# Fillers and a semaphore wait moved around the state rows on TensorE, in a block of mixer, experts and attention on 8 cores

## The chip, the cores and the metric

The kernel runs on the 8 NeuronCores of one Trainium2 chip. Each core works for itself: core 2b + h makes half h (128 rows) of batch b, and no core waits for another. The metric is device time in microseconds, that of the slowest core. Within a core TensorE (PE, matmuls), VectorE (DVE), ScalarE (ACT), GpSimd (POOL) and the DMA queue of SyncE (SP) run in parallel, each in its own order, held together by semaphores.

## The reference

`x` is (4, 256, 256), `ctx_1024` (4, 256, 128). Cut to what matters here:

```
x = x + tanh(g_xattn[0]) * ssm(ctx_1024, layernorm(x))      # state-space mixer
x = x + tanh(g_ffn[0])   * moe0(layernorm(x))               # 8 experts (top 2) and a shared one
x = x + tanh(g_xattn[1]) * attention(layernorm(x), ctx_1024, positions)
x = x + tanh(g_ffn[1])   * moe1(layernorm(x))               # 8 experts (top 2)

# inside ssm, 256 channels, 16 states n, 256 steps t:
state = state * exp(delta_t * A_n) + delta_t * u_t * B_t[n]
y_t   = sum over n of state[n] * C_t[n];   y = (y + D * u) * silu(z)
```

The change lies in the mixer alone.

## The kernel before

**Stages.** A core goes through the mixer, the first experts, the attention and the second experts. The order of instructions on each engine is written out by hand in the program of that engine; there is no planner. All weights are asked for by SP at the start of the kernel, in one queue.

**The mixer.** A core needs the outputs of its 128 steps (`T`). It gets the state at the start of these steps from the other 128 steps without scanning them: `exponents` (L1113) makes the exponents of 32-step blocks on TensorE, ACT turns them into factors (`factors(i)`, L588, eight of them, semaphore `factor_ready`), DVE multiplies each block by the turned input (`step_products(i)`, L806, `step_ready`), and `state_rows(e)` (L1127) sums over the steps for channel half e with 16 matmuls of 32 rows (32 records in the profile, as a matmul of f32 counts two). The result lies in `S0_BANKS[e]` (bank 6 and bank 2). It is copied to `s0_t` (half 0 by ACT, L620; half 1 by DVE, L858), turned by `state_turn(e)` (L1137, one transpose) and added to the inputs of the first step by DVE (`carried`, L822).

Then the 16 states are scanned in eight groups of two. For each group g ACT makes the decays (`decays(g)`, L599, four activations, written to PSUM), POOL (groups 2 to 7) or DVE (groups 0 and 1, L812) makes the inputs `dbu` (POOL: L468), DVE scans (`group_states(g)`, L828), POOL multiplies by C (`hc`, L478, groups 0 to 6; group 7 by DVE, L836 and L841), and TensorE sums the states into `Y_SSM` (L1199). The decays may be three groups ahead of the scans. At the end DVE makes `y_gated` (L872), and the first experts begin.

The rows of B and C are spread over all partitions by `spread` (L1121, four matmuls into one bank); ACT copies such a bank out (`widen_b`, L604, `b_copied`; `widen_c`, L610). `widen_b(2)` stands on ACT behind the copy L620, and the decays stand behind `widen_b(2)`.

**Fillers.** `keep_warm(n, spare)` (L1049) issues n matmuls of 512 columns of zeros into a bank that is free; nothing reads them. Which bank is free depends on the place: bank 6 holds the fourth block of exponents until factor 4, bank 2 the eighth until factor 8. The second state rows go to bank 2 as well.

Of the kernel before, what the change touches and what calls it, by code (L numbers as in the profile page):

```python
# [95 lines left out]
def program(nc, first, dt_w, x_batch, mixer_w, x_own, consts, consts_bf, kv, wq, wout, bout, gu0, down0, gu1, down1,  # L96
            out):
    ctx = ExitStack()
    with ctx:
# [6 lines left out]
        bank = [ctx.enter_context(nc.psum_tensor(f"bank{i}", [P, 512], F32)) for i in range(8)]  # L106
# [941 lines left out]
        def _(pe):  # L1048
            def keep_warm(n, spare):  # L1049

                for _ in range(n):
                    pe.matmul(spare[:, 0:FILL], warm.broadcast_to([P, P]), warm.broadcast_to([P, FILL]), start=True, stop=True)  # L1052
# [68 lines left out]
            def spread(to, row, n, done):  # L1121
                for j in range(4):
                    last = pe.matmul(to[:, j * T:(j + 1) * T], sel_b[:, row + n + j:row + n + j + 1].broadcast_to([96, P]), bc3[:, :],
                                     start=True, stop=True)
                last.then_inc(done, 1)

            def state_rows(e):  # L1127
                pe.wait_ge(bc_copied, 2)
                pe.wait_ge(step_ready, 4 * e + 4)
                for i in range(4):  # L1130
                    for j in range(4):
                        n = 4 * i + j
                        last = pe.matmul(S0_BANKS[e][j * BLOCK:(j + 1) * BLOCK, 0:P], b_steps[:, n * BLOCK:(n + 1) * BLOCK],
                                         steps[:, n, e * P:(e + 1) * P], start=(i == 0), stop=(i == 3), skip_group_check=True)
                last.then_inc(s0_rows, 1)

            def state_turn(e):  # L1137
                pe.wait_ge(s0_copied, e + 1)
                pe.transpose(S0_BANKS[0][:, (e + 1) * P:(e + 2) * P], s0_t[:, e, :], ident_f[:, :]).then_inc(s0_ready, 1)
# [18 lines left out]
            pe.wait_ge(delta_ready, 1)  # L1158
            spread(DVE_BANK, 0, 0, b_ready)
            pe.wait_ge(factor_ready, 4)  # L1160
            keep_warm(2, bank[6])
            state_rows(0)
            pe.wait_ge(b_copied, 2)
            spread(WIDE_BANK, 0, 12, b_ready)
            pe.wait_ge(factor_ready, 8)
            keep_warm(3, bank[2])
            state_turn(0)
            state_rows(1)
            pe.wait_ge(b_copied, 3)
            spread(WIDE_BANK, NS, 0, c_ready)  # L1170
# [363 lines left out]
```

## Time and profile before

| | |
|---|---|
| time, median of 3 runs | 109.50 us (109.47 to 109.65) |
| time of the profiled execution | 109.23 us |
| its span, slowest core (core 4) | 107.5 us |
| spans of cores 0 to 7 | 106.7, 107.4, 107.3, 107.1, 107.5, 106.6, 106.6, 107.4 us |
| busy on core 4: PE, DVE, ACT, POOL | 101.2, 69.4, 71.4, 46.5 us |

The profile is of one execution. The span runs from the first to the last instruction of a core; the time has some 1.7 us more around it. Times within the profile are counted from the start of the span. A filler counts as busy time of PE, so the 101.2 us aren't all work.

### The profile page before, as it was taken

The numbers are of one execution on the slowest core, as the hardware profiler recorded it, in microseconds if no ns is written. First come the engines' busy times: TensorE is split into PE (matmuls) and PEld (weight loads), VectorE is DVE, ScalarE is ACT, GpSimd is POOL, SyncE is SP. The second block draws the span as 40 slices with busy tenths as digits, with TensorE's granted clock in tenths as the row PEclk, the third lists the DMA queues.
The fourth block names the chain that finished last, engine by engine and source line by source line (L and its number), as shares of the span: only waits on it lengthen the run. The fifth ranks groups of instructions, "written<-read, shape, count | busy, mean of one in ns | idle before, by whom it ended". The sixth has DMA issues, their size and how long they took to land.

```text
span 107.5 us, 2245 instructions; the slowest of 8 cores (106.6 to 107.5 us)
## 1 busy us (share of the span) xinstructions
PE 101.2 (94%) x802; PEld 68.6 (64%) x802; DVE 69.4 (65%) x174; ACT 71.4 (66%) x156; POOL 46.5 (43%) x87
## 2 busy tenths in 40 slices
PE   6999999999999999999999998898999999999990
PEld 2477433667889755676779753456766666468870
DVE  0099899969989618995851057599879348743201
ACT  4468979799995078795959631899998724433310
POOL 6388759998999940892000006466420000000000
PEclk9999999999999999999999999999999999999999
DMA  2897999999999999823245300000000000000001
GB/s 42 203 261 189 311 293 301 340 315 308 293 315 325 343 325 316 311 79 95 82 134 153 128 0 0 0 6 0 0 6 0 6 0 0 3 0 0 0 3 49
DMA packets 5691, 14.86 MB, mean 138 GB/s; under 512 B 736, under 2 KB 2528, under 8 KB 5608
## 3 DMA queue, kind: packets, MB, share of 16 engines
q1 hardware_dynamic: 5680, 14.72, 44.9%
q8 instruction: 6, 0.10, 0.4%
q14 instruction: 5, 0.04, 0.1%
HBM read 14.20 MB, written 0.52 MB: 137 GB/s over the span
## 4 chain that ended last, share of the span: by engine, by line
PE 64%; DVE 15%; ACT 15%; issue 3%; POOL 0%; DVEq 0%; POOLq 0%
PE bank L1238 17%; PE bank L1260 11%; ACT bank L599 5%; PE bank L1052 5%; PE bank L1199 4%; PE bank L1344 3%; PE bank L1118 3%; PE bank L1249 3%; PE bank L1305 3%; DVE early L765 2%; PE bank L1334 2%; ACT room L701 2%; PE bank L1295 2%; ACT room L707 2%; DVE room L994 1%
## 5 line engine op out<-in xcount | busy, mean ns | idle before, releaser
L1238 PE MATMUL bank<-w_gu,xnt 128*128 128x384 f32 (+4 forms) x80 | 25.2, 461 | 0.1
L1238 PEld LDWEIGHTS bank<-w_gu,xnt 128*128 128x128 f32 x80 | 14.7, 189 | 8.1 <-issue 0.8
L1052 PE MATMUL bank<-warm 128*128 128x512 bf16 x48 | 14.2, 417 | 0.9 <-DVE mean_of L754 0.9
L960 DVE SCALAR_TENSOR_TENSOR experts_room<-experts_room,weight,bank 128x176 f32<-128x176 f32 (+9 forms) x25 | 7.7, 356 | 10.4 <-ACT experts_room L658 10.3
L1260 PE MATMUL bank<-w_down,experts_room 128*128 128x256 f32 (+1 forms) x56 | 13.6, 381 | 0.0
L658 ACT ACTIVATE experts_room<-bank,rstd_m 128x384 f32<-128x384 f32 (+2 forms) x10 | 5.5, 552 | 9.2 <-PE bank L1238 9.2
L989 DVE TENSOR_REDUCE mx<-bank 128x2 f32<-128x512 f32 x16 | 9.9, 683 | 2.6 <-PE bank L1305 2.6
L1260 PEld LDWEIGHTS bank<-w_down,experts_room 128*128 128x128 f32 (+1 forms) x56 | 9.9, 190 | 1.3 <-issue 0.3
L599 ACT ACTIVATE bank<-delta,a_neg 128x127 f32<-128x127 f32 x32 | 9.7, 365 | 0.0
L828 DVE TENSOR_TENSOR_SCAN room<-bank,room 128x512 f32<-128x512 f32 x8 | 9.4, 1214 | 0.4 <-ACT bank L599 0.4
L731 ACT ACTIVATE room<-bank 128x512 f32<-128x512 f32 x16 | 8.8, 598 | 0.6 <-PE bank L1334 0.3
L478 POOL TENSOR_TENSOR room<-room,experts_room 128x512 f32<-128x512 f32 x7 | 8.7, 1275 | 0.5 <-DVE room L828 0.3
L1199 PE MATMUL bank<-ident_f,room 128*128 128x128 f32 x60 | 8.4, 285 | 0.4 <-POOL room L478 0.3
L1199 PEld LDWEIGHTS bank<-ident_f,room 128*128 128x128 f32 x60 | 7.5, 191 | 1.3 <-POOL room L478 1.0
L683 ACT ACTIVATE k_stack<-consts_b 32x1024 bf16<-32x1024 bf16 x8 | 8.0, 1043 | 0.1
L1052 PEld LDWEIGHTS bank<-warm 128*128 128x128 bf16 x48 | 4.8, 107 | 5.1 <-issue 1.7
L468 POOL TENSOR_TENSOR room<-du,experts_room 128x512 f32<-128x512 f32 x6 | 7.5, 1271 | 0.2 <-ACT experts_room L604 0.2
L345 POOL TENSOR_TENSOR room<-room,cos_t 128x128 f32<-128x128 f32 x1 | 0.4, 398 | 16.0 <-ACT room L696 16.0
L701 ACT ACTIVATE room<-bank 96x512 bf16<-96x512 f32 x8 | 4.5, 592 | 2.8 <-PE bank L1295 2.6
L1305 PE MATMUL bank<-k_stack,room 96*128 96x256 bf16 x32 | 5.9, 274 | 0.3 <-ACT room L701 0.3
L1334 PE MATMUL bank<-room,k_stack 128*128 128x128 bf16 x64 | 6.0, 220 | 0.2
L673 ACT ACTIVATE experts_room<-bank 128x384 f32<-128x384 f32 (+2 forms) x10 | 4.5, 452 | 2.0 <-PE bank L1249 2.0
(227 smaller groups left out, 187.4 us busy)
## 6 DMA issues: line engine op xcount, KB each, us to landing
w_gu<-in_gu SPq DMA_DIRECT2D x6, 768.0 KB, 15.2
w_down<-in_down SPq DMA_DIRECT2D x8, 384.0 KB, 14.7
k_stack<-scratch SPq DMA_DIRECT2D x9, 128.0 KB
w_gu<-in_gu SPq DMA_DIRECT2D x1, 777.0 KB, 9.0
w_gu<-in_gu SPq DMA_DIRECT2D x1, 776.0 KB, 16.5
w_down<-in_down SPq DMA_DIRECT2D x2, 256.0 KB, 19.7
w_gu<-in_gu SPq DMA_DIRECT2D x1, 512.0 KB, 16.1
kvs<-in_kv SPq DMA_DIRECT2D x1, 384.0 KB, 5.5
```

The lines of the kernel that those rows point to most:

```text
L478: ch.then(pool.tensor_tensor(hc[:, g % 4, :, :, :], states[:, g % 4, :, :, :], of.unsqueeze(2).broadcast_to([P, 2, HALVES, T]), ALU.mult), ...
L599: ins = act.activation(to[:, j, e, 1:T], delta[:, e, 1:T], ACT.Exp, scale=a_neg[:, e, n:n + 1])
L683: ch.then(act.activation(k_stack[STACK:, heads, :], sel_head[:, heads].unsqueeze(2).broadcast_to([BLOCK, 4, L]), ACT.Copy), k_sel)
L731: ch.then(act.activation(p_exp[:, m % EXP_RING, :, :, :], S2_BANKS[m % 3][:, :].rearrange("p (h k l) -> p h k l", h=2, k=2), ACT.Exp, scal ...
L828: ch.then(dve.tensor_tensor_scan(states[:, g % 4, :, :, :].rearrange("p j e l -> p (j e l)"), DA_BANKS[g % RING][:, :], dbu[:, 2 * g:2 * g ...
L989: ch.then(dve.tensor_reduce(mx[:, 2 * m:2 * m + 2], S1_BANKS[m % 3][:, :].rearrange("p (h k) -> p h k", h=2), AX.X, ALU.max), max_done)
L1052: pe.matmul(spare[:, 0:FILL], warm.broadcast_to([P, P]), warm.broadcast_to([P, FILL]), start=True, stop=True)
L1199: last = pe.matmul(Y_SSM[:, e * P:(e + 1) * P], hc[:, g % 4, j, e, :], ident_f[:, :], start=False, stop=(g == GROUPS - 1), skip_group_chec ...
L1238: last = pe.matmul(banks[c % 2][:, 0:cols.stop - cols.start], xnt[:, e, :], w[:, e, cols], start=(e == 0), stop=(e == 1))
L1260: last = pe.matmul(Y_MOE[:, 0:D], ht[0:rows, c % 2, i, :], w_down[k][0:rows, c * KT + i, :], start=(c == 0 and i == 0), stop=(c == n - 1 a ...
L1305: last = pe.matmul(S1_BANKS[m % 3][:, s * L:(s + 1) * L], q_stack[0:STACK, h, :], k_stack[0:STACK, h, :], start=True, stop=True)
L1334: last = pe.matmul(S2_BANKS[m % 3][:, (2 * s + kt) * T:(2 * s + kt + 1) * T], k_stack[:, h, kt * P:(kt + 1) * P], q_stack[:, h, :], start= ...
```

## The change

Three edits in TensorE's order. The two fillers ahead of `state_rows(0)` are gone. `state_turn(0)`, which had stood behind the wait for the eighth factor and three fillers, now stands ahead of that wait. Behind the wait one filler is left, and `state_rows(1)` follows it. The other engines are unchanged.

```diff
             spread(DVE_BANK, 0, 0, b_ready)
             pe.wait_ge(factor_ready, 4)
-            keep_warm(2, bank[6])
             state_rows(0)
             pe.wait_ge(b_copied, 2)
             spread(WIDE_BANK, 0, 12, b_ready)
+            state_turn(0)
             pe.wait_ge(factor_ready, 8)
-            keep_warm(3, bank[2])
-            state_turn(0)
+            keep_warm(1, bank[2])
             state_rows(1)
             pe.wait_ge(b_copied, 3)
             spread(WIDE_BANK, NS, 0, c_ready)
```

## Rows read from the trace of the kernel before

**Rows 1.** Cores: span and mean granted TensorE clock.

```profile
core 4: 107.5 us, clock 1.000
```

**Rows 2.** Chain that ended last: shares by engine, then pieces (start us, us, what).

```profile
PE 64%; DVE 15%; ACT 15%; issue 3%; POOL 0%; DVEq 0%; POOLq 0%
...
19.37 0.44 PE bank L1052 x2
...
21.68 2.39 ACT bank L599 x8
...
31.95 0.89 PE bank L1199 x8
...
33.49 2.56 PE bank L1199 x20
36.08 0.43 DVE y_gated L872
```

**Rows 3.** PE in order of time, 13 to 24 us (start us, us, instruction).

```profile
19.21 0.60 PE L1052 MATMUL bank<-warm 128*128 128x512 bf16 x2
19.74 1.08 PE L1133 MATMUL bank<-room,b_steps 128*32 128x128 f32 x32
...
20.99 0.82 PE L1052 MATMUL bank<-warm 128*128 128x512 bf16 x3
21.64 0.27 PE L1139 MATMUL bank<-ident_f,s_t 128*128 128x128 f32 x1
21.84 1.08 PE L1133 MATMUL bank<-room,b_steps 128*32 128x128 f32 x32
```

**Rows 4.** PE's weight loads in order of time, idle time before them in brackets.

```profile
19.74 0.81 PEld L1133 LDWEIGHTS bank<-room,b_steps 128*32 128x32 f32 x32 [0.43 <-issue]
...
21.43 0.14 PEld L1139 LDWEIGHTS bank<-ident_f,s_t 128*128 128x128 f32 x1
```

**Rows 5.** ACT in order of time, 13 to 33 us.

```profile
19.07 1.10 ACT L588 ACTIVATE room<-bank 128x512 f32<-128x512 f32 x2
20.89 0.28 ACT L620 ACTIVATE s_t<-bank 128x128 f32<-128x128 f32 x1 [0.71 <-PE bank L1133]
...
30.36 2.41 ACT L599 ACTIVATE bank<-delta,a_neg 128x127 f32<-128x127 f32 x8
```

**Rows 6.** DVE in order of time, 13 to 38 us.

```profile
15.93 4.51 DVE L806 TENSOR_TENSOR room<-room,bank 128x512 f32<-128x512 f32 x7
...
20.35 0.68 DVE L806 TENSOR_TENSOR room<-room,bank 128x512 f32<-128x512 f32 x1
...
22.99 0.29 DVE L858 COPY s_t<-bank 128x128 f32<-128x128 f32 x1 [0.56 <-PE bank L1133]
...
23.97 4.57 DVE L828 TENSOR_TENSOR_SCAN room<-bank,room 128x512 f32<-128x512 f32 x4
...
31.64 2.39 DVE L828 TENSOR_TENSOR_SCAN room<-bank,room 128x512 f32<-128x512 f32 x2 [0.21 <-ACT bank L599]
...
34.85 0.42 DVE L841 TENSOR_TENSOR room<-room 128x256 f32<-128x256 f32 x1
```

**Rows 7.** POOL in order of time: three rows of core 4, then two of core 6.

```profile
20.05 4.97 POOL L468 TENSOR_TENSOR room<-du,experts_room 128x512 f32<-128x512 f32 x4
25.34 7.50 POOL L478 TENSOR_TENSOR room<-room,experts_room 128x512 f32<-128x512 f32 x6 [0.32 <-DVE room L828]
33.00 1.27 POOL L478 TENSOR_TENSOR room<-room,experts_room 128x512 f32<-128x512 f32 x1 [0.16 <-issue]
...
19.45 4.98 POOL L468 TENSOR_TENSOR room<-du,experts_room 128x512 f32<-128x512 f32 x4
24.49 8.93 POOL L478 TENSOR_TENSOR room<-room,experts_room 128x512 f32<-128x512 f32 x7
```

**Rows 8.** Line L1052 (fillers), min/median/max ns: 0 to 4.1 us, then 12 to 28 us.

```profile
L1052 PE MATMUL bank<-warm x7: 608/634/634, 0.9 to 3.4; 128*128 128x512 bf16 x7
...
L1052 PE MATMUL bank<-warm x21: 378/381/382, 11.7 to 23.9; 128*128 128x512 bf16 x21
```

## The prediction

> **What bounds the kernel now.** I read the spans of the cores first, then the chain of work that ended last, then the order of time on each engine from 13 to 38 us, then single lines. Core 4 has the longest span, 107.5 us at a granted clock of 1.000 [rows 1]. The chain gives TensorE (PE) 64% of the span, DVE and ACT 15% each, and no DMA at all [rows 2]: a time won early is passed on if the chain runs through the place where it is won.
>
> The edit lies in the state-space stage, between 19 and 24 us. The reader is to see that the chain goes through it on TensorE: two fillers (19.37, 0.44 us), the first state rows, a spread of four matmuls, and then over to ACT, whose decays (L599) start at 21.68 [rows 2]. The other three fillers, of 20.99, are not on that piece of the chain; they stand ahead of the first turn and of the second state rows [rows 3].
>
> From its widening of b on (L604, behind the copy of 20.89) ACT's order of time shows no idle time until the last decay ends at 32.77 (30.36 + 2.41) [rows 5]. DVE shows the other side: its scan of group 6 waited 0.21 us for ACT's decays and started at 31.64 [rows 6]. The seventh scan and GpSimd's (POOL's) last product at 33.00 follow from it [rows 6, 7], then DVE's own output product, which ends at 35.27, and TensorE's last rows, behind which DVE starts y_gated at 36.08 [rows 2, 6]. So the end of the stage is ACT's start plus work without a break.
>
> **The change part by part.**
>
> *Two fillers less ahead of state_rows(0).* The group of two starts at 19.21, the chain gives it 0.44 us, and the group of three stands 0.65 us ahead of the turn behind it (20.99 to 21.64) [rows 2, 3]: 0.215 us for one, 0.43 for two. What state_rows(0) waits for is there earlier: factor 4 and the first four step products are done by 19, since DVE makes seven products in 4.51 us from 15.93 on, 0.64 each, so the fourth ended about 18.5 [rows 6]. So state_rows(0) moves from 19.74 to 19.31. The bounds of this term: 0.43, and from above 0.53, the whole distance from 19.21 to 19.74 [rows 3]. I take 0.43, since something of the distance stays with any first weight load.
>
> What is queued behind it on TensorE is the spread of rows 12 to 15 (b_ready 4), which moves by the same 0.43. ACT's copy of the state rows (L620) had waited 0.71 us, and ACT's last factor ended at 20.17 (19.07 + 1.10) [rows 5]. The copy now starts at 20.46, still 0.29 after the factor, so ACT is not yet the limit and takes all of it. Its widening of b (L604) follows at 20.76, released by the spread's new end of 20.73, and the decays start at 21.25 in place of 21.68: **-0.43 us for the chain**.
>
> The state rows' first weight load and first matmul both start at 19.74, behind the fillers [rows 3, 4]: the fillers covered no load. The turn at 21.64 had its load at 21.43, under the three fillers [rows 3, 4]. By the Trainium skill (TensorE: Matmul & The Clock Gate, "Step-by-step: what each phase is for") TensorE's queue pulls a weight load ahead of matmuls in flight; by that rule the fillers could have hidden the first load as the three hid the turn's, and the sum would be 109.28 us (worked out among the rivals). The row at 19.74 says otherwise, and I take the row.
>
> *The wait for factor 8 and the fillers behind state_turn(0), one and not three.* The turn now waits for ACT's copy alone, which ends at about 20.74 (20.46 + 0.28 [rows 5]); the spread leaves TensorE at 20.71, so the turn starts at about 20.8. Its load is no longer ahead of it; that costs at most the 0.21 us by which it had led [rows 3, 4], and nobody waits for the turn before DVE has done its first input product, behind 22 us. Factor 8 ended at 20.17 [rows 5], before the new place of its wait and before the old one, so this wait costs nothing in either place. Behind the turn (0.20 us, 21.64 to 21.84 [rows 3]) stands one filler, 0.215: state_rows(1) could start at 21.2. It needs the eighth step product, which ends at 21.03 (20.35 + 0.68) [rows 6], so it is not held by DVE. It moves from 21.84 to about 21.2, by 0.62.
>
> What hides part of this: DVE's copy of the second state rows (L858) had waited 0.56 us until 22.99, so DVE is busy until 22.43 with work that doesn't move (its first input product and a small one with the carried state, L822), and the copy cannot start before 22.46 [rows 6]. So the first scan moves from 23.97 to 23.44, by 0.53 and not by 0.62. Then POOL: its products with b run from 20.05 to 25.02 and are not moved, and its first product with c started at 25.34, behind the first scan [rows 7]. It can start at 25.06, 0.28 earlier; of the 0.53 only 0.28 arrives there.
>
> *What the two give together.* Three lines meet before y_gated.
> - ACT: the decays are 0.43 earlier, so the scan at 31.64 starts at 31.21, the scans end 0.43 earlier, and DVE's own output product ends at 34.84 in place of 35.27 [rows 5, 6].
> - POOL: six products with c took 7.50 us [rows 7]; from 25.06 they end at 32.56. The seventh also waits for the scan that now ends 0.43 earlier, and starts at 32.57 in place of 33.00: also -0.43.
> - TensorE: behind the seventh product it has eight records, 0.89 us [rows 2]. From one engine to the next I count 0.07 us (the first four of ACT's eight decays from 30.36 end at 31.57, the scan starts at 31.64 [rows 5, 6]). They end at 33.84 + 0.07 + 0.89 = 34.80, before DVE's 34.84.
> All three allow 0.43. So y_gated starts at 35.65.
>
> The sum: 107.5 - 0.43 = 107.07 us of span, 109.23 - 0.43 = 108.80 us for the profiled execution. That one lies 0.27 us below the median of the three runs, 109.50; against the median it is **109.07 us**. No DMA is issued or moved by the change, and the chain behind 36.08 has no wait for one [rows 2].
>
> **The rivals.**
>
> *POOL sets the stage.* On core 6 the products with b ended at 24.43 (19.45 + 4.98) and those with c began at 24.49 [rows 7]: 0.06 us of idle time and not 0.32. There the seven took 8.93 us, that is 7.50 for six, 0.16 idle and 1.27; only about 0.13 of the 0.16 can be given back. Worked out on core 4's times: the seventh ends at 34.27 - 0.13 = 34.14, TensorE's eight records at 35.10, against 35.34 (35.27 + 0.07), where the last rows could start before [rows 2, 6]: the gain is 0.24, 109.26 us. For it speaks that a core can come into this order, against it that core 4, with the longest span [rows 1], is not in it, and that core 6 has one of the shortest. A bound for this: if the seventh moved not at all, 0.11 us, 109.39.
>
> *The scans set it, or more of the gap goes.* If the distance before state_rows(0) vanishes wholly, ACT starts 0.53 earlier, as the first scan does: 108.97 us.
>
> *A weight load laid open.* If the fillers did hide the first load of the state rows, as the three fillers hid the turn's 0.21 us ahead of it [rows 3, 4], 0.22 of the 0.43 is left: 109.28 us. The common start at 19.74 speaks against it. This is what the queue's rule above would make of the change.
>
> *The change moves nothing.* If what held state_rows(0) is not the fillers but a wait that ends at the same time, the time stays 109.50. The profile calls the end of the idle time before these loads an issue, without a releaser, so this isn't excluded; the factor and the products that it waits for end 0.6 us earlier, which speaks against it.
>
> *Slower: the lower clock.* The fillers keep TensorE active. The first seven in the kernel took 608 to 634 ns each, those between 12 and 24 us took 378 to 382 [rows 8]: the first had the lower of the two levels (1.2 and 2.4 GHz), by duration; the column of the granted clock shows 1.000 for the core. With four fillers (0.86 us) fewer between 19 and 22, and the first product with c only 0.28 earlier while TensorE is some 0.53 earlier, TensorE stands idle about 0.25 us more before its first rows of the output. If the clock fell to 1.2 GHz and stayed there in the last 20 records (2.56 us from 33.49 [rows 2]), these would take 2.56 us more, less 0.43: 111.6 us. It decides from 0.43 us of TensorE work at the lower level on that stretch. Against it: the 20 records of that last stretch take 0.13 us each at the full level, spread as they are by pauses for POOL and DVE, and the clock holds [rows 2]. The Trainium skill (TensorE: Matmul & The Clock Gate, "Why this matters for your kernels") ties drops within a kernel to long idle gaps between bursts of matmuls; a quarter of a microsecond more is none, and by that rule the chance is small.
>
> **How the numbers follow.** Three runs of before span 0.18 us; a change under 0.2% (0.22 us, 109.28) can't be told from none. The full 0.43: 0.60, with 109.00 to 109.18 for it. More, to 108.97 or a little below: 0.06. POOL's limit, 109.22 to 109.39: 0.14, of which 0.08 under 109.28. The load laid open, 109.28: 0.04, half on each side. Nothing moves: 0.10. The lower clock: 0.06, slower. Faster is 0.60 + 0.06 + 0.10 = 0.76, no difference 0.18, slower 0.06. The range from 108.92 to 109.36 leaves out the lower clock, no change, and a rest of the others, 0.19 together.
>
> **What would show it.** In the changed kernel's trace, counted from the end of the first factors: state_rows(0) 0.43 earlier, ACT's wait before L620 down from 0.71 to about 0.28, the start of the decays 0.43 earlier, ACT still without idle time until the last decay; no wait on DVE before L858; the first scan 0.53 earlier; no idle time on POOL before its first product with c; y_gated 0.43 earlier and every later stage of the same length. I am wrong if ACT's start doesn't follow the fillers, if POOL's seventh product or TensorE's rows end last before y_gated and give back less than 0.35, or if matmuls behind 22 us have the durations of the lower level.

## The result and the profile after

Seven executions of the changed kernel have a median of 109.01 us (108.75 to 109.16), the kernel before has 109.50 (109.13 to 109.69, seven as well). The ratio is 0.9956, 95% interval 0.994 to 0.9973: 0.44% faster, 0.3 to 0.6. 109.07 was predicted. The profiled execution took 109.06 us, with a span of 107.3 us on core 4. In a few executions, one of them of the kernel before, the cores of one die had a clock between 0.81 and 0.97 and the time was over 120 us; ratios and counts here leave them out.

The cores first (span, mean granted clock). All eight have a clock of 1.000; the fastest and the slowest:

```profile
core 3: 106.0 us, clock 1.000
core 4: 107.3 us, clock 1.000
```

They differ by 1.3 us, three times the gain, so absolute times can't be compared from one core or one kernel to the next. They can be compared from a common point on. I take the start of ACT's first factor. In the kernel before, on core 4 (ACT in order of time):

```profile
15.17 1.09 ACT L588 ACTIVATE room<-bank 128x512 f32<-128x512 f32 x2 [0.50 <-PE bank L1118]
```

And ACT of the changed kernel on its core 4, where that point lies at 15.41, 0.24 us later, ahead of anything that was changed:

```profile
15.41 1.09 ACT L588 ACTIVATE room<-bank 128x512 f32<-128x512 f32 x2 [0.50 <-PE bank L1118]
...
20.69 0.28 ACT L620 ACTIVATE s_t<-bank 128x128 f32<-128x128 f32 x1 [0.27 <-PE bank L1133]
...
30.18 2.41 ACT L599 ACTIVATE bank<-delta,a_neg 128x127 f32<-128x127 f32 x8
```

Its wait before the copy of the state rows is 0.27 us where [rows 5] had 0.71, and behind it ACT again has no idle time up to the last decay. Its chain that ended last (start, length, what):

```profile
16.13 0.43 PE bank L1052 x2
...
18.01 0.22 PE bank L1052
...
19.61 1.05 PE bank L1133 x32
...
21.48 2.39 ACT bank L599 x8
...
33.38 2.47 PE bank L1198 x20
35.88 0.44 DVE y_gated L872
```

The two fillers of 19.37 in [rows 2] are gone from it. Other fillers are still on it, among them the two of 16.13 and the one of 18.01, and I will come back to these. TensorE in order of time, and the weight load of the first turn:

```profile
19.21 0.40 PE L1123 MATMUL bank<-bc,consts_b 96*128 96x128 bf16 x4
19.54 1.08 PE L1133 MATMUL bank<-room,b_steps 128*32 128x128 f32 x32
20.55 0.40 PE L1123 MATMUL bank<-bc,consts_b 96*128 96x128 bf16 x4
21.02 0.33 PE L1139 MATMUL bank<-ident_f,s_t 128*128 128x128 f32 x1
21.50 1.08 PE L1133 MATMUL bank<-room,b_steps 128*32 128x128 f32 x32
```

```profile
21.02 0.14 PEld L1139 LDWEIGHTS bank<-ident_f,s_t 128*128 128x128 f32 x1 [0.24 <-ACT s_t L620]
```

The turn now waits for ACT's copy, and its load is no longer ahead of it, where [rows 4] had it 0.21 us ahead. DVE and POOL, the rows that answer to [rows 6] and [rows 7]:

```profile
22.44 0.23 DVE L822 SCALAR_TENSOR_TENSOR room<-bank,firsts,room 128x8 f32<-128x8 f32 x1
22.64 0.29 DVE L858 COPY s_t<-bank 128x128 f32<-128x128 f32 x1
...
23.62 4.57 DVE L828 TENSOR_TENSOR_SCAN room<-bank,room 128x512 f32<-128x512 f32 x4
...
31.45 2.39 DVE L828 TENSOR_TENSOR_SCAN room<-bank,room 128x512 f32<-128x512 f32 x2 [0.21 <-POOL room L478]
...
34.66 0.42 DVE L841 TENSOR_TENSOR room<-room 128x256 f32<-128x256 f32 x1
```

```profile
20.31 4.96 POOL L468 TENSOR_TENSOR room<-du,experts_room 128x512 f32<-128x512 f32 x4
25.24 7.42 POOL L478 TENSOR_TENSOR room<-room,experts_room 128x512 f32<-128x512 f32 x6
32.81 1.27 POOL L478 TENSOR_TENSOR room<-room,experts_room 128x512 f32<-128x512 f32 x1 [0.15 <-issue]
```

DVE's copy has no wait in front of it, and POOL no idle time before its first product with c (0.32 us in [rows 7]). The wait of the scan at 31.45, of group 6, is put down to POOL, where [rows 6] had ACT: POOL's fifth product and ACT's decays of that group both end at about 31.4 us. But the scan needs only POOL's third product (`group_states` waits for `hc_by_pool` at g - 3), which was done by about 29 us, so what it waits for are the decays; in e6, where POOL is earlier, the same wait is put down to ACT.

The table gives the starts in us from the first factor (start of a row less the start of that core's first L588). The same number came out within 0.02 us on nearly all cores of a kernel; where single cores differ by some 0.1 us, the table has the number of the others. So it resolves what the median of the times can't. "Rest" is the span less that point.

| kernel | state rows 0 | ACT copy | decays | state rows 1 | DVE copy | first scan | POOL's first c | y_gated | rest |
|---|---|---|---|---|---|---|---|---|---|
| before | 4.57 | 5.72 | 6.51 | 6.67 | 7.82 | 8.80 | 10.17 | 20.90 | 92.3 |
| changed | 4.13 | 5.28 | 6.07 | 6.08 | 7.23 | 8.21 | 9.81 | 20.47 | 91.9 |
| e1, front alone | 4.13 | 5.28 | 6.07 | 6.23 | 7.38 | 8.36 | 9.81 | 20.47 | 91.9 |
| e2, behind alone | 4.57 | 5.72 | 6.51 | 6.52 | 7.67 | 8.65 | 10.01 | 20.90 | 92.3 |
| e3, front doubled | 5.00 | 6.15 | 6.95 | 7.11 | 8.26 | 9.24 | 10.61 | 21.34 | 92.7 |
| e5, spread first | 4.48 | 5.63 | 5.81 | 6.44 | 7.59 | 8.56 | 9.93 | 20.35 | 91.7 |
| e6, POOL shorter | 4.13 | 5.28 | 6.07 | 6.09 | 7.23 | 8.21 | 9.58 | 20.47 | 91.9 |
| e8, one filler less | 3.91 | 5.06 | 5.85 | 6.01 | 7.17 | 8.14 | 9.81 | 20.25 | 91.6 |

y_gated is 0.43 us earlier, and the rest of the kernel follows by 0.4: nothing is given back behind it.

### The profile page after: what moved, and what is told of

It is laid out like the page before. It is cut to its first block, busy times and chain, and to the rows that moved or that the text cites. A ratio compares the mean times of both kernels' runs of the same rounds, so it can differ in the third digit from the quotient of the medians.

```text
span 107.3 us, 2234 instructions; the slowest of 8 cores (106.0 to 107.3 us)
## 1 busy us (share of the span) xinstructions
PE 100.6 (94%) x795; PEld 69.2 (65%) x798; DVE 69.0 (64%) x174; ACT 71.4 (67%) x156; POOL 46.6 (43%) x87
## 4 chain that ended last, share of the span: by engine, by line
PE 71%; ACT 13%; DVE 10%; issue 3%; POOL 0%; DVEq 0%; POOLq 0%
PE bank L1237 18%; PE bank L1259 11%; PE bank L1052 8%; ACT bank L599 5%; PE bank L1198 4%; PE bank L1343 3%; PE bank L1118 3%; PE bank L1248 3%; PE bank L1304 3%; PE bank L1333 2%; ACT room L701 2%; PE bank L1294 2%; ACT room L707 2%; PE bank L1079 2%; PE bank L1095 2%
## 5 line engine op out<-in xcount | busy, mean ns | idle before, releaser
L1052 PE MATMUL bank<-warm 128*128 128x512 bf16 x41 | 12.5, 423 | 1.1 <-DVE mean_of L754 0.9
L1052 PEld LDWEIGHTS bank<-warm 128*128 128x128 bf16 x44 | 4.6, 110 | 5.0 <-issue 1.7
```

## The experiments

Each kernel was timed in five rounds against the kernel before on the same chip. Its median there was 109.52 us for e1 to e4, 109.45 for e5 to e7 and 109.54 for e8 to e10.

**e1, the front alone.**

```diff
-            keep_warm(2, bank[6])
             state_rows(0)
```

> Only the two fillers ahead of the first state rows are taken out; the turn stays behind the wait and its three fillers. Theory (ACT's start sets the stage): decays, second state rows, first scan and y_gated all 0.43 us earlier than in the kernel before, so the whole gain of the change, 109.05 to 109.10 us against 109.50. Rival (the second state rows and the first scan count as much): these gain 0.43 here and 0.53 to 0.60 in the change, so the time would lie 0.1 to 0.2 us above the changed kernel's 109.01.

109.14 us, ratio 0.9969 (0.995 to 0.9988). In the trace the second state rows and the first scan are 0.15 us later than in the changed kernel (6.23 and 8.36), and POOL's first product (9.81) and y_gated (20.47) are exactly where it has them. The two fillers are the whole gain. The median lies 0.1 us above that of the changed kernel, inside both intervals; the trace doesn't bear out a difference. Core 4 of e1 is in the state of core 6 in [rows 7]: POOL's last four products with b start 5.22 us from the first factor, as there, and not 4.9. Its products with c then have no pause at all:

```profile
24.69 8.66 POOL L478 TENSOR_TENSOR room<-room,experts_room 128x512 f32<-128x512 f32 x7
```

They start at 10.15, 0.34 us behind the other cores, and y_gated comes at 20.56, only 0.10 us behind them.

**e2, the part behind alone.**

```diff
             keep_warm(2, bank[6])
             state_rows(0)
             pe.wait_ge(b_copied, 2)
             spread(WIDE_BANK, 0, 12, b_ready)
+            state_turn(0)
             pe.wait_ge(factor_ready, 8)
-            keep_warm(3, bank[2])
-            state_turn(0)
+            keep_warm(1, bank[2])
             state_rows(1)
```

> The two fillers ahead of the first state rows stay; the turn goes ahead of the wait for factor 8, with one filler behind it. Theory: the second state rows 0.2 and the first scan about 0.2 us earlier, ACT's decays not moved, so y_gated and the time stay: 109.50 within 0.1. Rival: the first scan's 0.2 us arrives through POOL, 109.3 us.

109.40 us, ratio 0.9993 (0.9982 to 1.0004). The first scan is 0.15 us earlier, POOL starts with c 0.16 earlier, and y_gated stays at 20.90. The rival falls: what is won at the scan and at POOL is waited away at the last scans, which hang on ACT's decays.

**e3, the front doubled.**

```diff
-            keep_warm(2, bank[6])
+            keep_warm(4, bank[6])
             state_rows(0)
```

> The kernel before with four fillers ahead of the first state rows, not two. Theory: each filler there costs its 0.215 us in full, so +0.43 us, 109.93 us, ACT's wait before its copy of the state rows 1.14 and not 0.71 us. Rival (the fillers fill a wait that is there anyway): under 109.6 us.

109.89 us, ratio 1.0063 (1.0035 to 1.0091). Every column of the table moves by +0.43 or +0.44. ACT's wait, in order of time on core 2:

```profile
21.54 0.28 ACT L620 ACTIVATE s_t<-bank 128x128 f32<-128x128 f32 x1 [1.15 <-PE bank L1133]
```

0.27, 0.71 and 1.15 us with none, two and four fillers: 0.22 us each, in full, in both directions.

**e4, no fillers in the stage.** The changed kernel, from `exponents(0, ...)` to the spread ahead of the output rows, with all six calls of `keep_warm` taken out:

```diff
             spread(WIDE_BANK, 0, 4, b_ready)
-            keep_warm(1, bank[2])
...
             last.then_inc(du_turned, 1)
-            keep_warm(2, bank[2])
             pe.wait_ge(factor_ready, 2)
...
             spread(WIDE_BANK, 0, 8, b_ready)
-            keep_warm(1, bank[2])
             pe.wait_ge(factor_ready, 3)
...
             pe.wait_ge(factor_ready, 8)
-            keep_warm(1, bank[2])
...
             spread(WIDE_BANK, NS, 0, c_ready)
-            keep_warm(1, bank[4])
...
             spread(DVE_BANK, NS, NS - 2 * BY_DVE, c_ready)
-            keep_warm(2, bank[4])
```

> The changed kernel without the six calls of fillers that are left from the first exponents to the spread ahead of the output rows (eight matmuls, 1.7 us of TensorE). Theory: none of them lies on what sets ACT's start or DVE's copy; second state rows at most 0.15 us earlier, time 109.0 within 0.1 of the changed kernel, if TensorE's clock holds. Rival (the fillers hold the clock): matmuls of this stage take the durations of the lower level somewhere behind 16 us, and the time goes above 109.5.

109.80 us, ratio 1.0021 (1.0006 to 1.0036), 0.8 us above the changed kernel: the rival was right, the clock does hang on the fillers. And the kernel falls into two. The busy time by stretch (PE, its weight loads, DVE, ACT, POOL, with counts, then granted clock, DMA share and GB/s), first on core 0, then on core 1 of the same execution:

```profile
15.00:17.00 2.00, 1.37 (x14) 0.69 (x10) 1.89 (x4) 1.85 (x4) 0.86 (x2) 1.00 1.00 313
17.00:19.00 2.00, 2.00 (x14) 0.75 (x12) 1.89 (x4) 2.00 (x6) 2.00 (x2) 0.99 1.00 315
19.00:21.00 2.00, 2.00 (x36) 1.44 (x34) 2.00 (x8) 1.15 (x3) 2.00 (x3) 0.50 0.96 352
...
19.00:21.00 2.00, 1.70 (x38) 1.13 (x37) 2.00 (x8) 1.92 (x6) 2.00 (x3) 1.00 0.99 332
```

and TensorE on core 0 and then on core 1:

```profile
16.29 1.13 PE L1118 MATMUL bank<-late,sums 32*128 32x512 f32 x4 [0.63 <-ACT room L588]
...
19.08 1.94 PE L1133 MATMUL bank<-room,b_steps 128*32 128x128 f32 x32
...
18.96 1.08 PE L1133 MATMUL bank<-room,b_steps 128*32 128x128 f32 x32
```

On core 0 the clock is at the lower of the two levels (0.50 is 1.2 GHz) from 19 us to some point between 21 and 23, and the first state rows take 1.94 us and not 1.08. Its y_gated comes 21.33 us from the first factor. Over all 12 executions 44 of the 96 cores have a mean clock of 0.981 to 0.984, at least two in every execution, and their spans have a mean of 107.60 us; the other 52 have 106.66. As the slowest core sets the time, every execution pays. In the profiled one the clock fell on three cores, between 18.4 and 19.0 us, on each of them ahead of the first state rows. Where the clock holds, y_gated comes at 20.25, 0.22 earlier than in the changed kernel. My theory had put that at nothing, so one of these fillers lies on the path.

**e5, the spread first.** Based on the changed kernel:

```diff
-            state_rows(0)
             pe.wait_ge(b_copied, 2)
             spread(WIDE_BANK, 0, 12, b_ready)
+            state_rows(0)
             state_turn(0)
...
+            widen_b(2)
             act.wait_ge(s0_rows, 1)
             ch.then(act.activation(s0_t[:, 0, :], S0_BANKS[0][:, 0:P], ACT.Copy), s0_copied)
-            widen_b(2)
```

> The changed kernel with the spread of rows 12 to 15 ahead of the first state rows on TensorE, and ACT's widening of b ahead of its copy of the state rows. ACT then has its widening to do while TensorE makes the state rows; its wait of 0.27 us should go, and the decays start about 0.23 us earlier than in the changed kernel. Theory (ACT's start, with POOL now without idle time before its first product with c): part of the 0.23 is lost at POOL; 108.85 to 108.95 us. Rival (ACT alone): the full 0.23, 108.78. Rival (POOL already sets the changed kernel): no gain, 109.01.

108.94 us, ratio 0.9956 (0.9939 to 0.9972), the same ratio as the changed kernel. The decays start 0.26 us earlier (5.81), y_gated 0.12 (20.35). The rest is lost at POOL, but not to its products with b, as I had expected: behind the spread the first state rows start 0.35 us later than in the changed kernel, the second ones with them, and so the first scan (8.56). POOL's first product with c waits for that scan, 9.93 and not 9.81, and from there its seven products have no pause up to the end of the stage:

```profile
25.02 8.66 POOL L478 TENSOR_TENSOR room<-room,experts_room 128x512 f32<-128x512 f32 x7
```

**e6 and e7, POOL shorter.** In the changed kernel (e6) and in e5 (e7). Both leave the gate at zero in 120 of the 128 columns of each half, and with it most of the mixer's output:

```diff
+            ch.then(dve.memset(y_gate_t[:, :, :], 0.0))
...
-                    ch.then(pool.tensor_tensor(y_gate_t[:, :, :], z_minus[:, :, :], z_exp[:, :, :], ALU.mult), ygate_ready)
+                    ch.then(pool.tensor_tensor(y_gate_t[:, :, 0:8], z_minus[:, :, 0:8], z_exp[:, :, 0:8], ALU.mult), ygate_ready)
```

> The changed kernel with POOL's product for the gate (0.73 us) cut to 8 of 128 columns; the rest of the gate is zero, so the mixer's output is left out for most rows. POOL is then some 0.5 us earlier at its first product with c. Theory (ACT sets the stage, POOL is level with it but not late): 109.01 within 0.1. Rival (POOL sets it): 0.1 to 0.3 us less.

> Both of the two edits before: the spread first and POOL's product for the gate cut (most of the gate is zero). Theory: with POOL out of the way ACT's 0.23 us arrive in full, 108.78 us, 0.05 to 0.15 under the kernel with the spread first alone. Rival (POOL plays no part): equal to the spread first alone.

e6: 108.99 us, ratio 0.996 (0.9945 to 0.9976). POOL starts with c 0.23 us earlier (9.58) and not the 0.5 that I had expected, since it then waits 0.23 us for the first scan. y_gated stays at 20.47: POOL doesn't set the changed kernel. The scan of group 6, on core 2:

```profile
31.18 2.39 DVE L829 TENSOR_TENSOR_SCAN room<-bank,room 128x512 f32<-128x512 f32 x2 [0.21 <-ACT bank L599]
```

e7: 108.92 us, ratio 0.9952 (0.9934 to 0.9971), with the numbers of e5 in every column (9.93 for POOL, y_gated at 20.35). My expectation for e7 was wrong: POOL stood behind the scan there, and a shorter product ahead of it is worth nothing.

**e8, the filler that was left on the chain.** Based on the changed kernel:

```diff
             spread(WIDE_BANK, 0, 8, b_ready)
-            keep_warm(1, bank[2])
             pe.wait_ge(factor_ready, 3)
```

> The changed kernel without one more filler: the one between the spread of rows 8 to 11 and the wait for factor 3. In the kernel without fillers the cores with the full clock had the first state rows 0.22 us and y_gated 0.22 us earlier than the changed kernel, although I had put all those fillers off the path. Theory: this one filler is the 0.22; y_gated 0.22 us earlier on every core, 108.8 us, clock 1.000. Rival (several fillers share it): under 0.1 us. Rival (it holds the clock): some cores at a lower mean clock and a time over 109.2.

108.71 us (median of five executions), ratio 0.9927 (0.9902 to 0.9953): the best kernel here together with e10. The decays and y_gated are 0.22 us earlier, the clock is 1.000 on all 40 cores. It is the filler of 18.01 in the chain of the changed kernel. The chain of e8 (core 2) goes from the spread to the exponents without it:

```profile
17.48 0.33 PE bank L1123 x4
17.81 1.06 PE bank L1118 x4
```

**e9, the gap bare, and e10, the gap alone filled.** e9 is the changed kernel without the first two calls of e4's diff (one and two fillers, around the turn of the inputs); e10 is e4 with the second of them, the two fillers ahead of the wait for factor 2, put back.

> The changed kernel without the three fillers around the turn of the inputs (one ahead of it, two behind it, ahead of the wait for factor 2); all later ones stay. TensorE then stands idle for about 0.6 us there. Theory: nothing is won, since TensorE waits for factor 2 anyway; and if this gap is what lets the clock fall in the kernel without fillers, some cores of most executions show a mean clock near 0.98 and the time is 109.2 to 110. Rival (the later, smaller gaps matter): clock 1.000, 109.0 us.

> The kernel without fillers, with the two fillers ahead of the wait for factor 2 put back and none besides (six matmuls fewer than the changed kernel). Theory (the gap of 0.6 us is what lets the clock fall): clock 1.000 on all cores, y_gated 0.22 us earlier than in the changed kernel, 108.8 us. Rival (fewer fillers in all let it fall): mean clocks near 0.98 on some cores again, over 109.2.

e9: 109.43 us (median of ten executions), ratio 0.9998 (0.9972 to 1.0024). In 5 of the 10 one core has a mean clock near 0.98, 5 of 80 in all. These have a mean span of 108.14 us, the others 106.78; the five executions take 109.63 to 110.16 us, the other five 108.97 to 109.22. Core 7 of the profiled one, TensorE in order of time, then its busy time by stretch:

```profile
16.39 1.13 PE L1118 MATMUL bank<-late,sums 32*128 32x512 f32 x4 [0.63 <-ACT room L588]
...
19.06 0.54 PE L1123 MATMUL bank<-bc,consts_b 96*128 96x128 bf16 x4
19.53 1.94 PE L1133 MATMUL bank<-room,b_steps 128*32 128x128 f32 x32
21.40 0.61 PE L1123 MATMUL bank<-bc,consts_b 96*128 96x128 bf16 x4
```

```profile
19.00:21.00 2.00, 2.00 (x34) 1.66 (x36) 2.00 (x7) 1.26 (x3) 2.00 (x3) 0.54 0.95 359
21.00:23.00 2.00, 2.00 (x30) 0.90 (x24) 1.48 (x3) 1.24 (x4) 1.92 (x3) 0.60 1.00 346
```

Its span was 108.3 us, y_gated 21.68 from the first factor; the seven other cores had 20.47, as the changed kernel. So these three fillers cost nothing, though the chain of the changed kernel goes through the two of 16.13: without them TensorE waits for factor 2, and the exponents behind start 1.14 us from the first factor in both. e10: 108.78 us, ratio 0.9926 (0.9904 to 0.9949), clock at 0.99 or above on all 48 cores, y_gated at 20.25 on most. The theory held in both, though fewer executions of e9 fell than I had expected: of e4's eight fillers the two in the gap were enough to keep the clock, and one costs 0.22 us. How sure that is: with the gap filled no execution on this chip had a core below 0.99 (17 of the kernel before, 5 of e8, 6 of e10), with the gap bare 5 of 10 had. That none of the other fillers is needed rests on the 6 of e10 alone. e4, which differs from e10 by these two fillers and fell in 12 of 12, ran on another chip.

## Why the prediction was right

**The chain through ACT: right, with its size.** It was predicted that the first state rows, ACT's copy, the decays and y_gated move by 0.43; measured 0.44, 0.44, 0.44 and 0.43, with ACT's wait at 0.27 (0.28 predicted). e1, e2 and e3 show the cause: the two fillers have the whole effect, the other part none, and two more fillers cost what two fewer give. The upper bound of 0.53 for the distance before the state rows was not reached; some 0.1 us of it stays between the spread and the rows without any filler. For the profiled execution the sum gave 108.80 us, and it took 109.06: the sum took the part ahead of the mixer's factors as unchanged, but the first factor came 0.24 us later on its slowest core. So the two profiled executions differ by 0.17 us, the medians by 0.49, and only the times from the first factor show the 0.43.

**The weight load laid open: didn't occur.** The 0.21 us of this rival were not paid at the state rows: they moved by the fillers' full 0.44, and their first load still starts with them. The Trainium skill (TensorE: Matmul & The Clock Gate, "Step-by-step: what each phase is for") has TensorE pull a weight load ahead of matmuls in flight; the turn's load in the kernel before agrees with it, 0.21 us ahead, the state rows' load does not. At the turn, where a wait now stands ahead of it, the load had led by 0.21 us and starts with the matmul, 21.02 both. Nothing on the chain waits for it.

**The part behind: right in its sum of nothing, two terms mis-sized.** The second state rows moved by 0.59 (0.62 predicted). For DVE's copy and the first scan I had taken 0.53; they moved by 0.59. The failing term is "the copy cannot start before 22.46": I read the 0.56 of idle time as the whole distance to DVE's last instruction, but the records of two instructions on DVE can overlap. The small product L822 starts at 22.44 in the changed kernel and the copy behind it at 22.64, before the product's 0.23 us are over. For POOL's first product I had 0.28, and it was 0.36: by the record the products with b end at 25.27 (20.31 + 4.96), but the next one starts at 25.24. Neither changes the sum, since both are waited away, as e2 and e6 show.

**POOL as a rival: shown not to set the stage.** It was drawn from core 6 of the kernel before. All cores of the changed kernel have y_gated at 20.46 or 20.47, and with POOL 0.23 us ahead (e6) nothing moved. In the changed kernel's profile no core is in the state of core 6, but core 4 of e1 is, with the same front: y_gated comes at 20.56 there, at 20.99 on core 6 of the kernel before. That is the full 0.43 again, where the rival had put 0.24. It had allowed the seven products to give back 0.13 of their 8.93 us; they gave back 0.27.

**The lower clock: the right danger in the wrong place.** The change didn't bring it: all clocks are 1.000. The idle time ahead of the first output rows is 0.35 us where it had been 0.26, so it grew by 0.09 us and not by the 0.25 that I had put, and it did nothing:

```profile
26.56 1.16 PE L1198 MATMUL bank<-ident_f,room 128*128 128x128 f32 x8 [0.35 <-POOL room L478]
```

But I had worked the clock out for the last 20 records, behind 33 us, and by the pauses that the change makes. What held it in e10 is two fillers in a gap ahead of the change: bare, that gap is 0.63 us. The Trainium skill (TensorE: Matmul & The Clock Gate, "Why this matters for your kernels"), cited in the prediction, ties drops to long gaps between bursts; here one gap of 0.63 us, followed by matmuls of 32 rows, was enough on 5 of 80 cores (e9), and the measurement decides. In e4 it was 44 of 96. Not all its other fillers can have a part in this: where a profile shows the fall (three cores of e4, one of e9), it stands between 18.4 and 19.2 us, ahead of the first state rows, and up to there e4 has only one filler fewer than e9, the one ahead of the third exponents. Whether that one or the other chip makes the difference is not shown; alone that filler is not needed (e8), nor with the gap filled (e10). What the chip counts was not tried.

**What I overlooked.** The chain of the kernel before has more fillers on it than the two of the change, among them one ahead of the third exponents (the wait for factor 3), with 0.22 us. I read the chain for the lines of the diff and not for all its fillers. e8 shows this one to be worth half of the change once more, and e9 shows that the chain alone doesn't tell it from those of the gap, which are on it too and cost nothing.

## What to carry to other kernels

A filler costs its full duration where nothing else holds what stands behind it (0.22 us each ahead of the state rows, 0.22 ahead of the third exponents), and nothing where its engine would wait for another up to the same time (those in the gap). The chain that ended last names the candidates and doesn't decide between the two: for each, look when the semaphore behind it would have been there. Take them out one place at a time and look at the clock of every core after each, since the one that holds the clock can be one that wins nothing by going. Where cores start at different times, measure from a common event behind the start: a shift of 0.2 us is plain there, while the median of the slowest core barely shows it.

## What the runs showed of the hardware

**The start sets the differences between cores.** The rest of the span behind the first factor is 91.9 us on core 3 as on core 4 of the changed kernel; their spans of 106.0 and 107.3 differ by the 1.3 us that lie between their first factors (14.12 and 15.41). The matmuls of f32 at the start, first on core 3, then on core 4:

```profile
3.79 1.04 PE L1079 MATMUL bank<-firsts 128*128 128x259 f32 x4
4.67 1.03 PE L1083 MATMUL bank<-ang_room 128*128 128x256 f32 x4
...
3.87 1.94 PE L1079 MATMUL bank<-firsts 128*128 128x259 f32 x4
5.60 1.70 PE L1083 MATMUL bank<-ang_room 128*128 128x256 f32 x4
```

The same eight records take 1.04 + 1.03 us on core 3 and 1.94 + 1.70 on core 4: core 3 was at the upper level ahead of them, core 4 only at their end, though both had run the same seven fillers from 0.92 on. Of the 1.6 us between the ends of these rows 1.3 reach the first factor. The column of the granted clock says 1.00 for both there; the durations say it, the column doesn't. What decides when the clock rises was not tried.

**On the chain the lower clock cost 1.2 us.** On core 7 of e9 the first state rows start 0.14 us later, as the spread ahead of them takes 0.54 us and not 0.40. They take 0.86 us more, and the spread behind them 0.21 (0.61 and not 0.40). Together that is 1.21 us, the shift of the decays (7.28 and not 6.07), and y_gated came 1.2 us later than on its neighbours. The turn and the filler behind it ran at the lower level too, but the decays don't wait for them.
